# GpSimd issues the gathers ahead before the scatters behind, in both edge passes of a graph layer

**Trace summary.** How to read it: one execution, slowest core, us unless ns; L and a number is a source line. 1 busy time by engine, 2 the same in 40 slices (tenths; PEclk the granted TensorE clock), 3 DMA queues, 4 the chain that set the end, 5 groups by cost and what they waited for, 6 DMA issues and landing times. The chain is left out here.

```text
span 3166.5 us, 66759 instructions
## 1 busy us (share of the span) xinstructions
PE 3024.2 (96%) x16330; PEld 2569.1 (81%) x16330; DVE 2669.2 (84%) x6859; ACT 2309.8 (73%) x4221; POOL 2252.0 (71%) x2678
## 2 busy tenths in 40 slices
PE   7959999999799999999997999999999979999999
PEld 4548888888688888888876888888888868888888
DVE  8979999999588877787776888888888869999997
ACT  0037777777577777777765888888888868888887
POOL 0037767767677777777775777777777748888887
PEclk9979999999899999999998999999999989999999
DMA  1049999999799999999988999999999967888885
GB/s 56 0 151 333 327 329 324 334 327 326 275 274 285 285 265 269 273 266 275 270 209 246 273 279 280 279 275 278 278 278 273 278 194 264 279 279 278 278 277 200
DMA packets 351014, 832.63 MB, mean 263 GB/s; under 512 B 46588, under 2 KB 174653, under 8 KB 350967
## 3 DMA queue, kind: packets, MB, share of 16 engines
q1 hardware_dynamic: 269431, 727.56, 66.5%
q0 software_dynamic: 81536, 104.53, 18.5%
HBM read 468.45 MB, written 363.47 MB: 263 GB/s over the span
## 5 line engine op out<-in xcount | busy, mean ns | idle before, releaser
L1254 POOL DMA_INDIRECT agg_d<-m_comb,m_rowi x196 | 316.9, 1617 | 148.2 <-DMA agg_d<-m_comb,m_rowi 61.5
L609 POOL TENSOR_TENSOR g_roots<-g_ve,minus_half 128x8 f32<-128x8 f32 x98 | 187.3, 1911 | 328.8 <-DVE g_ve L686 328.8
L915 POOL DMA_INDIRECT h_d<-k_comb,k_rowi x196 | 316.0, 1612 | 125.5 <-issue 42.4
L1592 POOL TENSOR_TENSOR f_x2b<-f_x,ffnb_row 128x256 f32<-128x256 f32 x392 | 358.1, 944 | 56.9 <-issue 32.1
L1046 PE MATMUL k_pG<-k_xt,k_en 128*128 128x257 f32 x1568 | 361.4, 382 | 15.5 <-ACT k_en L1126 15.0
L1688 PE MATMUL f_pA<-wabsT,f_absx 128*128 128x256 f32 x1568 | 370.2, 379 | 0.0
L1046 PEld LDWEIGHTS k_pG<-k_xt,k_en 128*128 128x128 f32 x1568 | 293.2, 189 | 77.2 <-ACT k_en L1126 25.1
L1688 PEld LDWEIGHTS f_pA<-wabsT,f_absx 128*128 128x128 f32 x1568 | 297.7, 190 | 41.4
L207 PE MATMUL g_pPQ<-wpq_hi,g_xTh 128*128 128x512 f32 x784 | 316.8, 404 | 0.0
L207 PE MATMUL g_pPQ<-wpq_hi,g_xTl 128*128 128x512 f32 x784 | 309.2, 394 | 0.0
L207 PE MATMUL g_pPQ<-wpq_lo,g_xTh 128*128 128x512 f32 x784 | 306.7, 391 | 0.0
(11 more groups left out here) (275 smaller groups left out, 9627.7 us busy)
## 6 DMA issues: line engine op xcount, KB each, us to landing
h_d<-g_h SPq DMA_DIRECT2D x98, 528.0 KB, 4.4
m_h<-h_d SPq DMA_DIRECT2D x98, 528.0 KB, 6.1
g_xt<-in_x SPq DMA_DIRECT2D x98, 512.0 KB
xT_d<-g_xTf SPq DMA_DIRECT2D x98, 512.0 KB, 6.7
q_d<-g_qs SPq DMA_DIRECT2D x98, 512.0 KB, 4.5
k_xTf<-xT_d SPq DMA_DIRECT2D x98, 512.0 KB
k_xt<-in_x SPq DMA_DIRECT2D x98, 512.0 KB
agg_d<-k_xb SPq DMA_DIRECT2D x98, 512.0 KB, 5.5
```

The lines of the kernel that those rows point to most:

```text
L609: pool.tensor_tensor(roots[a.u][:, 0:2 * ROWS], ve[a.u][:, :], minus_half[:, :], ALU.pow).then_inc(root_r, 1)
L915: pool.indirect_dma_start(h1_d[:, :], where, comb[a.b][:, c, :], None, compute_op=ALU.add).then_inc(scattered, 16)
L1254: pool.indirect_dma_start(agg2_d[:, :], where, comb[a.b][:, c, :], None, compute_op=ALU.add).then_inc(scattered, 16)
L1592: last = pool.tensor_tensor(x2b[a.b][:, r, :], x2[a.u][:, r, :], ffnb_row[:, :], ALU.add)
```

**Old kernel.**

| what | value |
|---|---|
| time, median of 3 (range) | 3177.58 us (3173.38 to 3180.64) |
| the profiled execution: its time, its span | 3168.63 us, 3166.5 us |
| busy: TensorE, VectorE, ScalarE, GpSimd | 96%, 84%, 73%, 71% of the span |
| scatter, first pass (L915) | x196, 316.0 us busy, mean 1612 ns, 125.5 us idle before |
| gather, first pass (L892) | x196, 252.0 us busy, mean 1286 ns, 59.4 us idle before |
| scatter, second pass (L1254) | x196, 316.9 us busy, mean 1617 ns, 148.2 us idle before |
| gather, second pass (L1237) | x196, 215.3 us busy, mean 1099 ns, 60.1 us idle before |

**Task.**

```python
deg = jax.ops.segment_sum(ew2, dst2, num_segments=n_nodes)
dinv = jnp.where(deg > 0, jax.lax.rsqrt(jnp.maximum(deg, 1e-30)), 0.0)
norm = dinv[src2] * ew2 * dinv[dst2]
xw = x @ W
msg = xw[src2] * norm[:, None]
out = jax.ops.segment_sum(msg, dst2, num_segments=n_nodes)
...
x = x + _L0_gnn_ref(xn, ...) + _L0_mix_ref(xn[None], ...)[0]
x = x + _L0_ffn_ref(_layernorm(x, axis=-1)[None], ...)[0]
```

**Patch.** In both edge passes the step of GpSimd calls `gathers` of the tile three ahead first and `scatters` of the tile behind second. The waits inside both stay as they are.

```diff
@@ first edge pass
                 def step(a):
+                    gathers(a.ahead(3))
                     scatters(a.ahead(-1))
-                    gathers(a.ahead(3))
                     of_roots(a.ahead(3))
                     of_edges(a.ahead(4))
```

**After the run.** About level: a run takes 0.40% more time than it did.

The changed kernel takes 3190.37 us (median of 5, 3188.10 to 3193.03), the kernel before 3177.58 us (also of 5, 3173.38 to 3180.64) in the same session: a ratio of 1.0040, 95% interval 1.0029 to 1.0051. It is slower by 12.8 us, inside the stated range. The profiled executions lie further apart, 3166.5 and 3187.7 us of span. The first edge pass of unchanged code took 790.2 us in one profiled execution and 800.3 us in another, that of the changed kernel 816.1 us (first to last exponential-sum matmul), so a single profile is good for the mechanism and not for the last 10 us.

The account below looks back on a forecast made before the run. The first pass was taken as paced by scatter, landing, next scatter (8.44 us), the second by TensorE. GpSimd's 0 to +8 us, mostly hidden, was entered as 1 us, giving 3178.6 us, range 3155 to 3200 us.

Parts of the forecast that it names:

- a later and an earlier landing of the scatters: First pass: gathers delay the landing 0.2 us per tile, giving 3194 us, or disturb it less, giving 3145 us at most.
- its own term for GpSimd: GpSimd's own path in the first pass: perhaps 0.1 us more per tile over 80 tiles, 0 to +8 us.
- Only the copies move around the loop.: GpSimd's step: same work per tile; old order scatters, gathers, small copies, new order scatters, small copies, gathers.
- The second pass can't pay: Second edge pass: TensorE is 100% busy in its stretch and GpSimd's 78% fits beside it, so no gain.
- The gathers right behind the copy that they wait for: First pass, GpSimd: gathers directly behind the edge record's copy add perhaps 0.1 us per tile, 0 to +8 us in all.
- Most of it is hidden behind the landing: First pass: of the 0 to +8 us on GpSimd most is hidden behind the scatters' landing; 1 us is added.
- The reading that the landing of the scatters: First pass: the loop scatter, landing, next scatter paces it at 8.44 us; the change touches neither landing nor the 0.93 us after.
- The strongest way to a slower end: GpSimd's DMA queue: gathers directly ahead of the scatters delay their landing 0.2 us per tile, 16 us, giving 3194 us.
- The win of up to 33 us: First pass: gathers start some 0.5 us later and disturb the landing less; at most 33 us, 3145 us, a small part expected.

Follow-up runs that it names:

- the two mending kernels: First pass only, against the kernel before: new order with the gathers' row numbers copied early, 3177.00 us (1.0011); scatters last in the step, 3179.34 us (1.0015).

**Why the prediction was right in its range and wrong in its middle.**

The main cause of the slower time is a new wait in GpSimd's loop of the first edge pass. In the old order the copy of a tile's edge record was followed by scatters, which don't need it; in the new one it is followed by the gathers that read their row numbers from it. GpSimd waits 0.90 us there, 80.8 us in 90 waits, and in the rounds read in detail its loop of scatters, copies and gathers, without slack, grows from 7.73 to 8.40 us. Unchanged code had no slack left ahead of the scatters in 20 and 29 of 84 rounds (two executions), the changed kernel in 71 of 82. With nothing moved and only that wait put into the old order the kernel took 3185.73 us against 3172.36 us (1.0039, 1.0025 to 1.0053), as much as the change cost within the intervals (1.0040, 1.0029 to 1.0051). With the new order kept and the wait removed, by copying the row numbers early, it took 3177.00 us against 3173.9 us; the swap in that pass without this took 3184.36 us. So 7.4 of 10.5 us go with the wait by this run, and all of it by the one before.

The prediction was 3178.6 us, with a range of 3155 to 3200 us. The measured 3190.37 us lies inside, but the ends of that range had been set by two other mechanisms, a later and an earlier landing of the scatters, and by nothing that costs 0.9 us on GpSimd; its own term for GpSimd, 0 to 8 us, ended at 3185.6 us. That the range held is luck as far as the mechanism goes.

- *"Only the copies move around the loop."* Right, and it was the key: the order is a ring, and what the swap changes in a steady ring is who stands next to whom. A kernel with the scatters moved to the end of the step, which keeps the old ring, ran its steady stretch at the old rate (2537 TensorE matmuls in 500 us, unchanged code 2531 and 2560, changed 2495).
- *The second pass can't pay, as TensorE is busy all the time there.* Right. The swap there alone gave a ratio of 1.0006 (0.9997 to 1.0016), with 80.4 us of the same wait and TensorE busy in 100 of 100 us.
- *The gathers right behind the copy that they wait for cost "perhaps 0.1 us" per tile on GpSimd, 0 to 8 us in all.* This is the step that failed. No run shows the 0.1 us. The wait was 0.90 us, +0.59 us over the issue time it replaced and +0.70 us on the round read in detail (0.93 and 0.65 us on average against two executions of unchanged code: GpSimd's work behind the scatters took 4.58 us in place of 3.79 and 4.07, and the next scatter starts 0.30 us after a gather in place of 0.16 us after a copy). The trace of the kernel before had it once: a scatter near the end of the second pass stood 0.93 us behind the copy that it waited for. It also showed a scatter restart 0.93 us after a landing showed at ScalarE. I took that for a property of landings. It fits a price of any indirect DMA that really has to wait.
- *"Most of it is hidden behind the landing", so 1 us in all.* Most of it was hidden: by the round read in detail 0.70 x 98 = 69 us were added to GpSimd's loop, and 12.8 us reached the time. The 1 us was too small because the time added was. The reading that the landing of the scatters (8.44 us in one round) paces the pass held for most rounds of unchanged code, not for all: the next round in the same stretch was 7.73 us (1259.97 to 1267.70) and had no idle time worth naming ahead of its scatter. The two loops take turns, and with the longer wait it was mostly GpSimd's turn.
- *The strongest way to a slower end: the gathers ahead in the queue delay the landing, 3194 us.* The time came out near that figure, for another reason. From the end of the second scatter to the sum copy that waits for the landing it was 3.86 and 3.79 us in two executions of unchanged code and 3.50 us in the changed kernel (medians, 1050 to 1550 us): the landing wasn't delayed by 0.2 us, it came sooner. And with the wait removed but the gathers still ahead, 7.4 us of 10.5 came back.
- *The win of up to 33 us if the gathers disturb the landing less.* The landing did come 0.3 us sooner, but so it did with the wait alone in the old order (median 2.94 us), where the gathers weren't moved, so it isn't shown that their place is the reason. Nothing of a win reached the time; the early stretch, where TensorE had been full, got slower too (506 matmuls in 100 us; unchanged code 538 and 524).

What stays open: the 0.11% and 0.15% that the two mending kernels still lost, with lower ends of 0.01% and 0.06%. For the one with the scatters last, the trace puts it in the start of the pass (500 matmuls from 900 to 1000 us, unchanged code 538 and 524). All kernels with the gathers ahead of the scatters in the step had 500 to 513 there, those with the scatters first 524 to 538. So a smaller part of the loss, 3.1 to 5.4 of 10.5 us by the two mending kernels, may belong to the place of the scatters and not to the wait; why the start is slower wasn't isolated. Open is also why a kernel with one more copy and wait between the copy and the gathers took 3204.70 us, 20 us over the swap in the first pass alone: GpSimd's work behind the scatters grew by 0.14 us per tile on average, the round by 0.27 us.

**What to carry to other kernels.**

Read a step that repeats as a ring before moving a block in it: a swap that changes nothing in the amount of work can place a consumer right behind its producer on the same engine. Keep something between the copy that makes the row numbers and the indirect DMA that reads them. Where two loops of nearly the same length take turns (here 7.73 us of GpSimd and up to 8.44 us through the landing), time added to the shorter one is hidden only in part, and one round of a timeline isn't enough to say which of them paces the pass.

**What the runs showed of the hardware.**

- An indirect DMA of GpSimd that has to wait for GpSimd's own copy starts 0.90 us after it (about 1.1 us where the wait was put in by itself ahead of a scatter); a copy that waits for a copy starts 0.17 us after it; an indirect DMA with its semaphores already there starts 0.16 us after a copy, or 0.30 us after another indirect DMA. The runs show these times and not what they are spent on.
- GpSimd's copies of 4 to 12 elements per partition take 0.2 us alone. In the round of the changed kernel read in detail they took 1.4 to 1.7 us and ended only after VectorE's two operations beside them (L996 and L989). The Trainium skill, "SBUF — State Buffer", section "Who interferes with whom", says that a VectorE instruction with two SBUF inputs contends with a GpSimd instruction that reads SBUF. The trace agrees: both operations have two inputs in SBUF.
- The first gather of a tile took 2.00 us with VectorE's subtraction (L989, two SBUF inputs) beside it, the second 0.97 us without. The same section of that page infers that such an operation leaves the making of descriptors alone. For a gather whose row numbers lie in SBUF the rows here point the other way. Between 950 and 1640 us of the kernel before, 73 gathers began while L996 or L989 was running, median 1.99 us; the other 95 had a median of 0.98 us. In the changed kernel none of 164 began so, and the longest took 1.19 us. No run changed that overlap and nothing else.
